# The variance of the attention output row: from VectorE's statistics to a squaring pass on ScalarE

**Profiler page.** The page is one execution under the profiler, slowest core; times in us unless marked ns, Lnnn a source line. Parts: engine busy times, 40 slices in busy tenths (PEclk is TensorE's granted clock), DMA queues, the critical chain, the costliest instruction groups (busy, mean ns, idle before and its releaser), DMA issues.

```text
span 1747.4 us, 33184 instructions; the slowest of 8 cores (1733.6 to 1747.4 us)
## 1 busy us (share of the span) xinstructions
PE 1575.0 (90%) x10806; PEld 876.8 (50%) x10806; DVE 1355.6 (78%) x2154; ACT 1209.3 (69%) x2004; POOL 155.8 (9%) x201
## 2 busy tenths in 40 slices
PE   2788888888888898669999999999999999999996
PEld 1455555555555555434544444444445444544443
DVE  3677777778888887657787878887888878787865
ACT  3578787777878787656767676767667676767671
POOL 0110111111111111100000000000000000000000
PEclk9899999989999999789999999999999999999998
DMA  8868988886998878992101010101010010101000
GB/s 277 275 212 262 279 283 270 268 301 201 269 274 268 255 243 257 262 250 88 49 25 49 25 49 25 50 25 49 25 40 34 25 50 25 49 25 49 25 25 24
DMA packets 76344, 241.88 MB, mean 138 GB/s; under 512 B 8720, under 2 KB 26256, under 8 KB 71696
## 3 DMA queue, kind: packets, MB, share of 16 engines
q1 hardware_dynamic: 75456, 236.09, 42.4%
q0 software_dynamic: 720, 3.67, 1.3%
HBM read 200.93 MB, written 42.47 MB: 139 GB/s over the span
## 4 chain that ended last, share of the span: by engine, by line
PE 61%; DVE 13%; ACT 8%; DMA 8%; issue 7%; POOL 1%; SPq 1%; DVEq 1%; ACTq 0%; POOLq 0%
PE F L824 25%; PE F1a L809 13%; PE F1b L809 12%; PE KO L613 3%; DMA s_E<-lts 3%; PE TPa L737 2%; ACT s_E L1333 2%; PE TPb L737 2%; DVE s_ksm L913 1%; PE QBa L628 1%; ACT s_wst L1289 1%; PE KO L715 1%; DVE s_xres L886 1%; DMA pts<-s_ltp 1%; DVE s_Ab L964 1%
## 5 line engine op out<-in xcount | busy, mean ns | idle before, releaser
L824 PE MATMUL F<-s_w2r,s_qhfm 128*128 128x512 fp8e4 x2048 | 464.4, 380 | 0.5 <-ACT s_qhfm L1358 0.5
L824 PEld LDWEIGHTS F<-s_w2r,s_qhfm 128*128 128x128 bf16 x2048 | 195.5, 98 | 214.0 <-issue 3.2
L809 PE MATMUL F1a<-s_w1r,s_qxfm 128*128 128x512 fp8e4 x1024 | 234.4, 382 | 8.0 <-ACT s_qxfm L1358 7.2
L809 PE MATMUL F1b<-s_w1r,s_qxfm 128*128 128x512 fp8e4 x1024 | 231.4, 379 | 0.0
L1481 ACT ACTIVATE s_gel<-F1a,s_c1col 128x1024 f16<-128x1024 f32 x64 | 71.2, 1112 | 184.3 <-PE F1a L809 184.2
L809 PEld LDWEIGHTS F1a<-s_w1r,s_qxfm 128*128 128x128 bf16 x1024 | 100.7, 98 | 131.2 <-issue 12.8
L613 PE MATMUL KO<-s_wk,s_xnT 128*128 128x512 bf16 x480 | 133.5, 441 | 32.7 <-DVE s_xres L886 27.1
L1333 ACT ACTIVATE s_E<-s_E,s_ebias 128x128 f32<-128x128 f32 x512 | 156.7, 390 | 6.1 <-POOL s_E L536 6.0
L809 PEld LDWEIGHTS F1b<-s_w1r,s_qxfm 128*128 128x128 bf16 x1024 | 98.8, 98 | 113.6 <-issue 0.3
L1020 DVE TENSOR_REDUCE s_sm<-s_gel 128x1 f32<-128x4096 f16 x32 | 141.4, 4420 | 3.5
L1488 ACT ACTIVATE s_junk<-s_gel 128x1024 f16<-128x1024 f16 x128 | 134.4, 1050 | 5.9
(11 more groups left out here) (175 smaller groups left out, 2652.3 us busy)
## 6 DMA issues: line engine op xcount, KB each, us to landing
s_E<-lts SPq DMA_DIRECT2D x32, 1024.0 KB, 7.9
s_wst<-w1T SPq DMA_DIRECT2D x64, 512.0 KB, 9.1
s_wst<-w2T SPq DMA_DIRECT2D x64, 512.0 KB, 9.0
s_xin<-x SPq DMA_DIRECT2D x32, 512.0 KB, 8.4
s_Pb<-pts SPq DMA_DIRECT2D x64, 256.0 KB, 10.3
s_xres<-x SPq DMA_DIRECT2D x32, 512.0 KB, 10.3
x2s<-s_xres SPq DMA_DIRECT2D x32, 512.0 KB, 8.3
s_xq<-x2s SPq DMA_DIRECT2D x32, 512.0 KB, 4.3
```

The source lines that it names most:

```text
L809: i = e.matmul(out, qxfm[c % 2][:, kc * 128:(kc + 1) * 128], w1r[:, lo:lo + 512], start=False, stop=(kc == 7), skip_group_check=True)
L824: i = e.matmul(F2[:, eh * 512:(eh + 1) * 512], qhfm[:, kc * 128:(kc + 1) * 128], w2r[:, kc * D + eh * 512:kc * D + (eh + 1) * 512], start= ...
```

**Timings so far.**

- time, median of 3: 1745.95 us (1744.14 to 1750.28)
- profiled execution: 1749.05 us; span of its slowest core 1747.4 us
- TensorE matmul busy: 1575.0 us (90%)
- VectorE busy: 1355.6 us (78%)
- ScalarE busy: 1209.3 us (69%)
- GpSimd busy: 155.8 us (9%)
- 200 to 300 us: TensorE, VectorE, ScalarE busy: 88.5, 77.5, 79.4 us; granted clock 0.97; DMA 0.88
- 500 to 600 us: the same: 86.4, 88.2, 80.9 us; granted clock 0.95; DMA 0.92

**Reference program.**

```python
x = x + _layernorm(attn(_layernorm(x)))     # this study is about this line
x = x + _layernorm(ffn(_layernorm(x)))

def _layernorm(x, axis=-1, eps=1e-5):
    m = jnp.mean(x, axis=axis, keepdims=True)
    v = jnp.var(x, axis=axis, keepdims=True)
    return (x - m) / jnp.sqrt(v + eps)

# attn: q, k, v = x Wq', x Wk', x Wv', 16 heads of 64; k /= norm(k)
#   k_bar = k.mean(-1); gamma, lam = sigmoid(W_gamma k_bar + b_gamma), sigmoid(W_lambda k_bar + b_lambda)
#   rho = (1 - lam) gamma;  S = rho S + (1 - rho) v k';  y = q S  (a scan over t)
#   out = y Wo'
# ffn: layernorm, quantize rows, ternary w1, gelu, layernorm, quantize rows, ternary w2
```

**Change tried.** For each chunk, ScalarE reads the output projection in PSUM once, with Square at a scale of 1/32, and sums along the row: since 1/32 squared is 1/1024, the sum is the mean of the squares, which is the variance of a row whose mean is zero. The squares themselves go to the tile Vw, which holds nothing needed at that time. VectorE waits for this sum in place of the projection, and no longer does its two statistics and the aggregation; it adds 1e-5 to ScalarE's sum as before. The new pass stands in ScalarE's program behind the gate logarithm and ahead of the normalization of the input chunk c + 7.

```diff
-    bns_o = sb1("bns_o", [128, 12], F32)
+    osq = sb1("osq", [128, 2], F32)
...
-    mvo = sb1("mvo", [128, 2], F32)
...
+    osq_done = sem("osq_done")
...
         def ln_out_a(c):
-            e.wait_ge(o_full, c + 1)
-            moments(KO, bns_o, mvo)
-            L.done(e.tensor_scalar(smo[:, 0:1], mvo[:, 1:2], 1e-5, None, ALU.add), v_out)
+            e.wait_ge(osq_done, c + 1)
+            L.done(e.tensor_scalar(smo[:, 0:1], osq[:, c % 2:c % 2 + 1], 1e-5, None, ALU.add), v_out)
...
+        def square_o(c):
+            e.wait_ge(o_full, c + 1)
+            L.settle()
+            L.done(e.activation(Vw[:], KO[:], AF.Square, scale=1.0 / 32.0,
+                                accum_out=osq[:, c % 2:c % 2 + 1]), osq_done)
+
...
             if i == 1 and c + 4 < NTT:
                 gate_log(p + 2)
+            if c < NTT:
+                square_o(c)
             if c + 7 < NTT:
                 ln_in_c(c + 7)
```

**Predicted.** The prediction took a ring of in-order engines to bound the attention part, with no single engine full. Its sum was 1746 + 5 (odd rounding chunks) + 2 (earlier stretch) - 1 (last chunk) = 1752 us, range 1735 to 1763.

**Outcome.** Slower: a run takes 1.5% more time than it did.

The kernel became slower: 1774.86 us as the median of its four runs against 1745.13 us before; the ratio is 1.0146, 95% interval 1.0087 to 1.0204, so about 25 us. Of the four runs (1766.88, 1767.16, 1782.55 and 1908.42 us) the last, with a granted clock of 0.87 to 0.88 on four cores, is left out of the ratio, and the third, with 0.944 to 0.956 on four cores in place of about 0.965, stretches its interval. In the profiled execution, 1767.16 us, the mean span of the eight cores rose from 1740.5 to 1760.9 us.

What follows compares the result with a forecast made beforehand.

Steps and rivals of the forecast that it cites:

- the rings that set the pace: Attention part: no engine is full; a ring of in-order engines sets the end of a chunk, and the added pass lies in it.
- VectorE's relief would come back only in part: Rounding stretch: 1.7 us a chunk leaves VectorE, mostly becoming idle time ahead of the reductions of k; only 0.48 us returns.
- The strongest rival: Rounding stretch: VectorE bounds its 16 chunks, each returning 1.7 us less half a microsecond; 1727 us; faster by over 0.3%: 0.23.
- an odd rounding chunk grows by the pass less what comes back: Odd chunks of the rounding stretch: 1.15 - 0.48 = 0.7 us more each; seven such chunks give 5 us.
- in the weight-sum stretch waits hide most of the pass: Earlier stretch: ScalarE's waits up to 1.77 us for GpSimd's mask hide the pass in some chunks; 2 us on the others.
- the last chunk gains 1 us: Last chunk: one pass is shorter than two and an aggregation, so 1 us is taken off.

**Why the prediction had the direction right and the size wrong.**

The main cause of the loss is that the squaring pass lengthens ScalarE's in-order program, which lies in the rings that set the pace, while the work taken from VectorE gives back little. Adding a pass of the same length to ScalarE, while VectorE kept its own statistics, gave 1.0194 of the time before; by the mean span of the eight cores that is 34 us for 37 us of work. Leaving VectorE's statistics out and putting nothing in their place gave 1.0047, no gain at all. Only beside the pass was the relief worth something: the change, which has both, gave 1.0146 (interval 1.0087 to 1.0204), a mean span 22 us above the one before, so 12 us came back for 55 us of VectorE's work. The slowest core lost about 25 us, where 6 us (1746 to 1752) were forecast, with a range up to 1763 us. Two terms of the sum failed: 2 us for the stretch with the weight sums, which took 7.7 us more, and 1 us taken off for the last chunk, behind which 5.6 us were added.

- **That VectorE's relief would come back only in part: right.** I gave it 0.48 us in each odd chunk of the rounding stretch, read from one chunk in which the reductions of k began that far behind ScalarE's copy of k. In most odd chunks it was 0.1 to 0.2 us. VectorE's time before the reductions did turn into waiting: there was no gap ahead of them before, and 1.69 us after. With the pass in both kernels, the statistics left out made an odd chunk about 0.4 us shorter (23.6 to 23.1 us), so the term is near in size. In the weight-sum stretch I gave it no term of its own, and there it came to 9.3 us beside the pass. The strongest rival, that VectorE bounds the rounding stretch and each of its 16 chunks gives back over a microsecond, is refuted: without the statistics and without a pass that stretch took 342.4 us, against 342.3.
- **That an odd rounding chunk grows by the pass less what comes back: right.** Forecast 0.7 us; from one copy of the attention row to the next the odd chunks 15 to 23 took 23.1 us in place of 22.2, so 0.9. The stretch as a whole took 6.5 us more where 5 were forecast. The Trainium skill (ScalarE: Activation LUTs, Rules for kernel authors) budgets about 0.3 us for an ACTIVATE with a pointer operand as its bias, plus about 0.83 ns an element; by that the pass is an estimated 1.15 us, and the trace has 1.02 us and 0.20 us for the read of the sum, which overlap by 0.1.
- **That in the weight-sum stretch waits hide most of the pass: wrong, and the largest miss.** I put 2 us there; it was 7.7. I took a wait of 1.77 us for GpSimd's mask as slack. Such waits of ScalarE did shrink, from 5.3 to 0.7 us in all in that stretch, but they were not what set its pace. The mask ends with a load that belongs to a ring: ScalarE's gate logs are stored to HBM, loaded back as the decay tile, masked by GpSimd, and only then does GpSimd compute the scale of the output row, with which VectorE reads out PSUM and frees it for the k projection, whose result leads through ScalarE to the next gate logs. About 15.7 us of a pair's 42.0 are these transfers, and they did not get shorter with less work on VectorE; the pass of the odd chunk lies in the rest, 26.3 us before and 27.8 after. With the pass but no wait for the projection that part was 27.8 too, and with the wait but a pass of 2 columns 26.9: here the length of the pass costs, and the wait little. Without VectorE's statistics and without a pass, VectorE only waited longer for the scale, 29.6 us in that stretch in place of 9.9.
- **That the last chunk gains 1 us: wrong, in sign.** I looked at the output row alone, where one pass is shorter than two and an aggregation. But ScalarE's next instructions seed the first feed-forward tile and need nothing of that row. They now stand behind a wait for the last output projection, and the stretch behind ScalarE's last copy of an attention row grew from 988.6 to 994.2 us. TensorE stood still for 3.88 us, and its next sixteen matmuls took 5.3 us in place of 3.6. With the last chunk's statistics put back on VectorE the stretch fell from 995.1 to 989.9 us on the four cores whose granted clock was not lowered (0.962 to 0.966). With a pass that waits for nothing it was 988.1 us on the five cores that did not wait for a late load of weights, no more than before, and with the wait and a pass of 2 columns 992.2 on all eight, so most of this part is the wait.
- **What stays open.** The 0.47% (0.20 to 0.73) that the kernel without VectorE's statistics lost was not forecast. It is no accident of the slowest core: the mean span of the eight cores rose from 1740.0 us over 14 runs to 1744.7 over 10. In its profile 2.7 us of it are in the weight-sum stretch and 1.5 us between chunks 29 and 31, both busy with DMA. A store-to-load leg of 9.4 us in place of 9.1 and longer single waits of TensorE ahead of the k projection go with it, but no run singled out one of them. The kernels with the wait alone and with the pass alone lack VectorE's statistics as well; counted from 1.0047, each adds 0.46% (1.0093), and both together would give 1.0139, near the 1.0146 of the change. By mean spans the same sum is 4.7 for the relief, 5.9 for the wait and 8.1 for the pass, 18.7 of the 22.4 us. That speaks for the 4.7 us being a part of the loss too, but it rests on the parts adding up, which no run shows.

The Trainium skill (Perfetto Trace Analysis, Optimization Strategies) says, for a matmul engine that waits, to work on the engines that block the critical path; the runs agree. VectorE was the busier of the two, 88 against 81% between 500 and 600 us, and yet less work on it alone gained nothing (1.0047), while more work on ScalarE cost nearly its full length (1.0194).

**What to carry to other kernels.**

Before work is moved from a busy engine to a less busy one, follow the ring, not the shares: measure on both engines the gap-free run between the two hand-overs, and count as gained only what shortens a gap-free run and as lost all that lengthens one. Read more than one trip of the loop: here the one that was read had 0.48 us where most had 0.1 to 0.2. A wait that ends with a transfer is slack only if the transfer was not itself started by the end of the same ring. And look at what stands next in the receiving engine's program at the last trip of the loop: a new wait there holds up work of the next phase.

**What the runs showed of the hardware.**

Two things were not expected. Taking 54 us of busy time off VectorE, with nothing added anywhere, did not make the kernel faster at all (1.0047, interval 1.002 to 1.0073). And after the wait of 3.88 us for the seed, the first sixteen feed-forward matmuls took 5.2 to 5.3 us on all eight cores, where the next sixteen took 3.62 and the first sixteen of the kernel before 3.6, so that a wait of TensorE at that place cost more than its own length. On core 5 the granted clock was 0.50 from 778 to 780.4 us, its lower level of 1.2 GHz, and 1.00 from 781 us on. The same was seen behind waits for a load: with the pass that waits for no projection, three cores waited 3.12 to 4.13 us for their weights, and their first sixteen took 5.13 to 5.30 us, against 3.6 on the five that did not wait. With the pass of 2 columns the wait was 3.03 us, and six cores took 3.61 us and two 5.30.
